# A shared expert computed for pairs of samples with seven block products in place of eight

## The edit

The shared expert leaves the walk over one sample's tiles. Samples go in pairs (a, b). Gate and up of both samples for 128 hidden units form a 2x2 block product (gate/up by input halves, times input halves by samples), and it is computed with seven block products in place of eight. These use sums of the weight blocks (`combined`) and differences of the two samples' inputs (`tx`), which are split into high and low parts as well. Partial sums are copied out of PSUM by ScalarE while the same bank goes on adding, and VectorE adds the pieces. The combined and split weights are prepared during the walks of samples 0 and 1, stored to DRAM, and loaded for each tile of each pair into two buffers (896 KB) and three (256 KB, down). The pair's eight tiles come after the 16 own tiles of sample 1 (pair 0) and of samples 2, 4 and 6 (pairs 1 to 3).

```diff
-TILES = (SWIGLU_TILES, (TOP_K + 1) * GEGLU_TILES)
-OWN = (SWIGLU_TILES, TOP_K * GEGLU_TILES)
-def is_shared(layer, j):
-    return layer == GEGLU and j % 3 == 2
+TILES = (SWIGLU_TILES, TOP_K * GEGLU_TILES)
+PAIRS = BATCH // 2
+PRODUCTS = 7
+PART_G1, PART_U0, PART_U1, PART_S1, PART_S2, PART_S3, PART_S4 = range(PRODUCTS)
+SIDES_W = PRODUCTS * P
+T1, T2, T3, T4 = range(4)
+T_ORDER = (T1, T2, T4, T3)
+PREPARE_FROM = 13
...
-        shared_hi = sb("shared_hi", [P, GEGLU_TILES // CHUNK, CHUNK * TILE_W], F32R)
-        shared_lo = sb("shared_lo", [P, GEGLU_TILES // CHUNK, CHUNK * TILE_W], F32R)
+        shared_raw = raw_chunk[:, RAW_SLOTS, :].rearrange("p (h w) -> p h w", w=TILE_W)
+        sides = sb("sides", [P, 2, 2, SIDES_W], F32R)
+        downs = sb("downs", [P, 3, 2, DIM], F32R)
+        sides_kept = nc.dram_tensor("sides_kept", (GEGLU_TILES, P, 2, SIDES_W), F32).ap()
+        downs_kept = nc.dram_tensor("downs_kept", (GEGLU_TILES, P, 2, DIM), F32).ap()
+        combined = sb("combined", [P, 4, P])
+        tx_hi = sb("tx_hi", [P, 4, TOKENS], F32R)
+        tx_lo = sb("tx_lo", [P, 4, TOKENS], F32R)
...
+            def load_pair(pair, start, end):
+                for t in range(start, end):
+                    g = first_tile_of_pair(pair) + t
+                    if g == 0:
+                        for i in range(2):
+                            sp.wait_ge(sides_stored[i], 16 * GEGLU_TILES // 2)
+                            sp.wait_ge(downs_stored[i], 16 * GEGLU_TILES // 2)
+                    wait(sp, p4_done, g - 1)
+                    sp.dma_start(sides[:, g % 2].bitcast(F32), sides_kept[t]).then_inc(sides_landed[g % 2], 16)
+                    wait(sp, pair_down_done[0], g - 2)
+                    sp.dma_start(downs[:, g % 3].bitcast(F32), downs_kept[t]).then_inc(downs_landed[g % 3], 16)
...
+            load_geglu(0, 0, 8)
+            load_geglu(1, 0, 8)
+            load_geglu(2, 0, 2)
+            load_pair(0, 0, 2)
+            load_geglu(2, 2, 4)
+            load_pair(0, 2, 8)
...
+            def pair_tile(pair, t):
+                g = first_tile_of_pair(pair) + t
+                a, b = 2 * pair, 2 * pair + 1
+                prior = 1 if pair == 0 else a
+                (a_hi, a_lo), (b_hi, b_lo) = x_parts(a), x_parts(b)
+                chain, fifth_bank, second_bank = ps_first[:, t % 2, :], ps_second[:, 0, :], ps_second[:, 1, :]
+                def product(bank, part, x_hi, x_lo, start, stop):
+                    at = part * P
+                    w_hi, w_lo = sides[:, g % 2, 0, at:at + P], sides[:, g % 2, 1, at:at + P]
+                    onto = not start
+                    pe.matmul(bank, w_hi, x_hi, start=start, stop=False, skip_group_check=onto)
+                    pe.matmul(bank, w_hi, x_lo, start=False, stop=False, skip_group_check=onto)
+                    return pe.matmul(bank, w_lo, x_hi, start=False, stop=stop, skip_group_check=onto)
+                def down(n):
+                    if t > 0:
+                        pair_down(g - 1, *((1, 0), (1, 1), (0, 0), (0, 1))[n])
+                    elif n < 2:
+                        down_half(GEGLU, prior, TILES[GEGLU] - 1, n)
+                pe.wait_ge(sides_landed[g % 2], 16 * (g // 2 + 1))
+                if t == 0:
+                    pe.wait_ge(xs_lo_done, CT * sample_no(GEGLU, b) + CT)
+                    pe.wait_ge(tx_lo_done, 4 * (pair + 1))
+                if t < 2:
+                    pe.wait_ge(gated_done, tile_no(GEGLU, prior, TILES[GEGLU] - 2 + t) + 1)
+                else:
+                    pe.wait_ge(gelu_a_done, g - 1)
+                product(chain, PART_U0, a_hi[:, 0, :], a_lo[:, 0, :], True, True).then_inc(p1_done, 1)
+                if t == 0:
+                    pe.wait_ge(hidden_done, tile_no(GEGLU, prior, TILES[GEGLU] - 2) + 1)
+                else:
+                    pe.wait_ge(up_b_done, g)
+                product(fifth_bank, PART_S1, tx_hi[:, T1, :], tx_lo[:, T1, :], True, True).then_inc(p5_done, 1)
+                if t == 0:
+                    pe.wait_ge(hidden_done, tile_no(GEGLU, prior, TILES[GEGLU] - 1) + 1)
+                else:
+                    pe.wait_ge(up_a_done, g)
+                product(second_bank, PART_U1, a_hi[:, 1, :], a_lo[:, 1, :], True, True).then_inc(p2_done, 1)
+                pe.wait_ge(s1_kept, g + 1)
+                product(chain, PART_S2, tx_hi[:, T2, :], tx_lo[:, T2, :], False, True).then_inc(p6_done, 1)
+                pe.wait_ge(s5_kept, g + 1)
+                product(fifth_bank, PART_S4, b_hi[:, 1, :], b_lo[:, 1, :], False, True).then_inc(p3_done, 1)
+                down(0)
+                pe.wait_ge(s2_kept, g + 1)
+                product(chain, PART_S3, tx_hi[:, T3, :], tx_lo[:, T3, :], False, True).then_inc(p7_done, 1)
+                down(1)
+                down(2)
+                pe.wait_ge(s3_kept, g + 1)
+                product(chain, PART_G1, tx_hi[:, T4, :], tx_lo[:, T4, :], False, True).then_inc(p4_done, 1)
+                down(3)
...
+            def pair_walk(pair, then):
+                for t in range(GEGLU_TILES):
+                    pair_tile(pair, t)
+                hidden_products(GEGLU, then, None, 0)
+                g = first_tile_of_pair(pair) + GEGLU_TILES - 1
+                for side in (1, 0):
+                    for m in range(CT):
+                        pair_down(g, side, m)
...
+            def keep_shared(t):
+                act.wait_ge(shared_lo_done, t + 1)
+                act.dma_start(sides_kept[t], sides[:, t % 2].bitcast(F32)).then_inc(sides_stored[t % 2], 16)
+                act.dma_start(downs_kept[t], downs[:, t % 2].bitcast(F32)).then_inc(downs_stored[t % 2], 16)
...
+            def pair_tile(pair, t):
+                g = first_tile_of_pair(pair) + t
+                prior = 1 if pair == 0 else 2 * pair
+                chain, fifth_bank = ps_first[:, t % 2, :], ps_second[:, 0, :]
+                act.wait_ge(p1_done, g + 1)
+                if t < 2:
+                    act.wait_ge(hid_lo_done, tile_no(GEGLU, prior, TILES[GEGLU] - 2 + t) + 1)
+                wait(act, pair_lo_done[0], g - 1)
+                keep(hidden[:, t % 2, :], chain, s1_kept)
+                act.wait_ge(p5_done, g + 1)
+                wait(act, gate_b_done, g)
+                keep(fifth[:, :], fifth_bank, s5_kept)
+                if t > 0:
+                    split_pair_hidden(g - 1, 1)
+                    split_pair_hidden(g - 1, 0)
+                act.wait_ge(p6_done, g + 1)
+                wait(act, pair_lo_done[1], g)
+                keep(hidden[:, 2, :], chain, s2_kept)
+                act.wait_ge(p7_done, g + 1)
+                if t == 0:
+                    act.wait_ge(hidden_done, tile_no(GEGLU, prior, TILES[GEGLU]))
+                wait(act, pair_hidden_done[1], g)
+                keep(gated[:, 1, :], chain, s3_kept)
+                act.wait_ge(gate_b_done, g + 1)
+                act.activation(gated[:, 1, :], gated[:, 1, :], ACT.Gelu_apprx_tanh).then_inc(gelu_b_done, 1)
+                act.wait_ge(p4_done, g + 1)
+                wait(act, pair_hidden_done[0], g)
+                act.activation(gated[:, 0, :], chain, ACT.Gelu_apprx_tanh).then_inc(gelu_a_done, 1)
...
+            def own_walk(b):
+                pair = b // 2
+                steps = (1, 4, 7, 10) if b == 0 else (3, 9, 13, 14) if b % 2 == 0 else ()
+                for j in range(TILES[GEGLU]):
+                    i = TILES[GEGLU] * b + j - PREPARE_FROM
+                    activate(GEGLU, b, None, j)
...
+                    split_hidden(GEGLU, b, j)
+                    if j - 1 in steps:
+                        split_tx(pair, steps.index(j - 1))
+                    coming = ahead(GEGLU, b, b % 2, j, 2)
+                    if coming:
+                        split_weights(*coming)
+                    if b < 2 and i > 0 and i % 2 == 1 and i // 2 < GEGLU_TILES:
+                        split_shared(i // 2)
+                    if b < 2 and i > 1 and i % 2 == 0 and i // 2 <= GEGLU_TILES:
+                        keep_shared(i // 2 - 1)
...
+            def combine_shared(t):
+                dve.wait_ge(shared_landed[t % CHUNK], 16 * (t // CHUNK + 1))
+                g0, g1, u0, u1 = (shared_raw[:, t % CHUNK, k * P:(k + 1) * P] for k in range(4))
+                s1, s2, s3, s4 = (combined[:, k, :] for k in range(4))
+                dve.tensor_tensor(s1, g0, g1, ALU.add).then_inc(combined_step, 1)
+                dve.tensor_tensor(s3, u0, g0, ALU.subtract).then_inc(combined_step, 1)
+                dve.wait_ge(combined_step, 4 * t + 2)
+                dve.tensor_tensor(s2, s1, u0, ALU.subtract).then_inc(combined_step, 1)
+                dve.wait_ge(combined_step, 4 * t + 3)
+                dve.tensor_tensor(s4, u1, s2, ALU.subtract).then_inc(combined_step, 1)
...
+            def make_tx(pair, step):
+                a, b = 2 * pair, 2 * pair + 1
+                to, other = tx[:, step % 2, :], tx[:, 1 - step % 2, :]
```

(203 more changed lines are left out.)

263 lines of the change are left out of this document (163 added, 100 removed).

## The program it belongs to

```python
def _gemma_mlp(x, gate_w, up_w, down_w):
    g = jnp.einsum('bsh,hi->bsi', x, gate_w)          # 256 -> 1024
    u = jnp.einsum('bsh,hi->bsi', x, up_w)
    return jnp.einsum('bsi,ih->bsh', jax.nn.gelu(g, approximate=True) * u, down_w)
# per sample: its 2 experts of highest weight (weights w, sel), and one shared expert for all samples
out = sum over the two chosen e of  w_e * _gemma_mlp(x, skill_gate[e], skill_up[e], skill_down[e])
out = out + _gemma_mlp(x, shared_gate, shared_up, shared_down)
x = x + out
```

## Baseline

| | |
|---|---|
| device time, median of 3 | 984.06 us |
| the profiled execution's own time | 984.81 us |
| its span in the profile | 982.2 us |
| TensorE busy, matmuls | 976.7 us (99%), 4324 |
| VectorE busy | 584.3 us (59%) |
| ScalarE busy | 452.7 us (46%) |
| granted TensorE clock | 1.00 (full) throughout |
| one matmul from start to end, mean | 389 ns (the next one starts before that end) |
| the chain that ended last | TensorE 98%, VectorE 1% |
| TensorE's waits in all, listed | 1.0, 0.8, 0.2 and 0.2 us |
| data moved | 78.21 MB, mean 80 GB/s |

### Its profile

How to read it: one execution, slowest core, us unless ns; L and a number is a source line. 1 busy time by engine, 2 the same in 40 slices (tenths; PEclk the granted TensorE clock), 3 DMA queues, 4 the chain that set the end, 5 groups by cost and what they waited for, 6 DMA issues and landing times.

```text
span 982.2 us, 11828 instructions
## 1 busy us (share of the span) xinstructions
PE 976.7 (99%) x4324; PEld 808.5 (82%) x4324; DVE 584.3 (59%) x834; ACT 452.7 (46%) x715; POOL 0.2 (0%) x4
## 2 busy tenths in 40 slices
PE   9999999999999999999999999999999999999998
PEld 7888888888888888888888888888888888888886
DVE  5887877776555555555555555555455555555554
ACT  5555555454444444344444444444444434444442
POOL 0000000000000000000000000000000000000000
PEclk9999999999999999999999999999999999999999
DMA  9522222222212111211112211111211122121101
GB/s 345 208 96 86 76 97 85 83 91 73 89 65 85 65 65 65 86 65 65 64 62 81 67 69 56 65 64 65 86 65 65 65 86 64 65 65 65 33 1 43
DMA packets 18102, 78.21 MB, mean 80 GB/s; under 512 B 3072, under 2 KB 3968, under 8 KB 18048
## 3 DMA queue, kind: packets, MB, share of 16 engines
q1 hardware_dynamic: 17904, 77.45, 22.9%
q10 hardware_dynamic: 144, 0.05, 0.0%
HBM read 73.29 MB, written 4.19 MB: 79 GB/s over the span
## 4 chain that ended last, share of the span: by engine, by line
PE 98%; DVE 1%; ACT 0%; DMA 0%; issue 0%
PE ps_first L368 10%; PE ps_out L368 10%; PE ps_second L370 10%; PE ps_first L370 10%; PE ps_first L369 10%; PE ps_out L370 10%; PE ps_out L369 10%; PE ps_second L369 10%; PE ps_second L368 10%; PE ps_mix L368 2%; PE ps_mix L370 2%; PE ps_mix L369 2%; PE ps_first L467 1%; DMA params<-params_in 0%; PE ps_mix L474 0%; DVE hidden L891 0%
## 5 line engine op out<-in xcount | busy, mean ns | idle before, releaser
L675 ACT ACTIVATE hidden_hi<-hidden 128x512 fp32r<-128x512 f32 x224 | 141.7, 632 | 337.6 <-DVE hidden L887 201.6
L808 DVE TENSOR_TENSOR hidden_lo<-hidden,hidden_hi 128x512 fp32r<-128x512 f32 x224 | 155.1, 692 | 156.5 <-ACT hidden_hi L675 156.5
L887 DVE SCALAR_TENSOR_TENSOR hidden<-ps_second,top_w,gated 128x512 f32<-128x512 f32 x128 | 96.0, 750 | 160.3 <-PE ps_second L370 159.2
L666 ACT ACTIVATE gated<-ps_first 128x512 f32<-128x512 f32 x192 | 114.7, 597 | 158.8 <-PE ps_first L370 158.8
L808 DVE TENSOR_TENSOR ring_lo<-raw,ring_hi 128x768 fp32r<-128x768 f32 (+1 forms) x162 | 153.3, 947 | 6.3 <-ACT ring_hi L643 0.6
L643 ACT ACTIVATE ring_hi<-raw 128x768 fp32r<-128x768 f32 x159 | 132.3, 832 | 0.0
L368 PE MATMUL ps_out<-hidden_hi,ring_hi 128*128 128x512 f32 x320 | 124.6, 389 | 0.1
L369 PE MATMUL ps_out<-hidden_lo,ring_hi 128*128 128x512 f32 x320 | 124.5, 389 | 0.0
L370 PE MATMUL ps_out<-hidden_hi,ring_lo 128*128 128x512 f32 x320 | 124.5, 389 | 0.0
L368 PE MATMUL ps_first<-xs_hi,ring_hi 128*128 128x512 f32 x318 | 123.9, 390 | 0.2 <-DVE ring_lo L808 0.2
L369 PE MATMUL ps_first<-xs_lo,ring_hi 128*128 128x512 f32 x318 | 123.7, 389 | 0.0
(11 more groups left out here) (125 smaller groups left out, 1240.4 us busy)
## 6 DMA issues: line engine op xcount, KB each, us to landing
raw<-geglu_w_in SPq DMA_DIRECT2D x64, 768.0 KB, 4.3
raw<-swiglu_w_in SPq DMA_DIRECT2D x15, 768.0 KB, 4.4
out<-x SPq DMA_DIRECT2D x7, 512.0 KB, 2.9
raw<-shared_w_in SPq DMA_DIRECT2D x4, 768.0 KB, 4.3
x<-x_in SPq DMA_DIRECT2D x1, 2560.0 KB, 13.3
raw<-mix_w_in SPq DMA_DIRECT2D x4, 256.0 KB, 4.9
raw<-mix_w_in SPq DMA_DIRECT2D x2, 512.0 KB, 5.6
x<-x_in SPq DMA_DIRECT2D x2, 512.0 KB, 8.1
```

What stands on the lines that cost most here:

```text
L666: act.activation(gated[:, j % 2, :], ps_first[:, j % 2, :], ACT.Gelu_apprx_tanh)\
L675: act.activation(hidden_hi[:, j % 2, :], hidden[:, j % 2, :], ACT.Copy).then_inc(hid_hi_done, 1)
L808: return dve.tensor_tensor(out_lo, whole, hi.bitcast(F32), ALU.subtract)
L887: last = dve.scalar_tensor_tensor(out=to, in0=second, scalar=top_w[:, b, k:k + 1], in1=gate, op0=ALU.mult, op1=ALU.mult)
```

## Expected

TensorE was taken to bound the kernel, 976.7 us busy in 4324 matmuls. The terms summed as 984.1 - 21.7 + 9.0 + 1.4 + 10.8 + 3.5 = 987.1 us; predicted 987 us, range 974 to 996.

## Timing with the edit

Change in run time: +1.2%.

The kernel after takes 996.09 us, the median of 4 runs (995.13 to 997.61), against 984.05 us for the kernel before on the same chip. The ratio is 1.0124, with a 95% interval of 1.0112 to 1.0136, so the change makes it slower by 12.0 us. The profiled execution took 997.61 us, with a span of 995.8 us, 13.6 us over the span before; of the four it is the longest.

The account below looks back on a forecast made before the run.

Parts of the forecast that it names:

- The saving: On TensorE, a pair's shared tile takes 33 matmuls instead of 36; over 32 pair tiles 96 matmuls go, 21.7 us.
- The waits ahead of pairs 1 to 3: Before pairs 1 to 3 the last input difference is split late, ending 3.6 us late; three times, 10.8 us.
- Pair 0's load behind the last store: Pair 0 loads from DRAM only after the last store; both take about 10.5 us, issued some 7 us before: 3.5 us.
- the restart: On TensorE after a wait: the first matmul took 0.50 us and not 0.23, so 0.27 us is added.
- Waits inside the pair tiles: First down product, due at 3.39 us, waits for sample b's hidden split: about 0.32 us in 28 tiles, 9.0 us.
- the four first tiles: With fewer down products there, the last product waits for a copy, 0.35 us each: 1.4 us.
- The strongest way to the other side: Short operations overlap: waits inside pair tiles vanish, those ahead of pairs halve, about 972 us; faster by over 0.2%: 0.40.

## Afterwards

### Why the prediction came out on the right side and much too small

The main cause of the measured 12.0 us: ahead of three of the four pairs TensorE waited 4.06 us for the rest of the last input difference, and that idle time halved its clock for about the next 5 to 6 us of matmuls. With the differences made one tile earlier, and nothing else changed, the kernel took 979.5 us and not 996.1: these waits and what follows them cost 16.6 us, more than the whole loss. Without them the seven products pay, by 4.6 us against the kernel before, and by 9.6 us with one more reordering, of ScalarE's work inside the pair tiles.

The prediction was 987 us in a range of 974 to 996. The measured 996.09 us lies just outside, and the loss is four times the one forecast. Point by point:

- **The saving.** It said that 96 matmuls of 0.226 us go, 21.7 us. The count is 4228 after 4324, and at full clock the distance between starts is still 0.227. Right.
- **The waits ahead of pairs 1 to 3.** It took 3.6 us each for the last input difference to come through ScalarE's and VectorE's queues. The queue and its order are those of the trace, and the wait was 4.06 us. The queue began 0.3 us after the pair was due and not 0.4 us before, mostly because making the difference (0.69 us on VectorE, from 441.69 us) also sits in front of the last hidden value (from 442.30 us). It then ran 0.25 us shorter than the sum of its operations, which overlap. Right in mechanism, 12.2 us and not 10.8.
- **What follows the waits: the step that failed.** The sum charged TensorE for the idle time ahead of the pairs alone and took every later matmul at 0.226 us, so the cost of a wait to the clock stood at nothing. In the trace the granted clock fell from 1.00 to 0.50 in the wait, which are its levels of 2.4 and 1.2 GHz, and matmuls were then 0.427 us apart. When 17 matmuls with no use filled each of the three waits, the clock stayed at 1.00 there and the kernel took 989.4 us, 6.7 us less. The Trainium skill, "TensorE: Matmul & The Clock Gate", section "What's actually happening", describes this: half rate is the default and activity releases it. The trace agrees, with 0.50 behind 4 us of idleness. The same page of the Trainium skill, section "Wait — 56ns, not 53.3ns?", gives 426.7 ns from start to start at half rate for 512 columns, and the trace shows 427. At full rate it gives 215.7 ns and the trace 227, so here the measurement decides. The prediction had a trace with the clock at 1.00 throughout and did not ask what the waits that it forecast would do to it.
- **Pair 0's load behind the last store.** It said 3.5 us, from 10.5 us for the last store and the first load together (4.3 us for 768 KB would scale to 11.5). They took 9.3 us, from the store's issue at 298.36 us to the product at 307.70; the wait was 2.4 us, and 4.1 us with the half clock and the restart, the 0.11 us that the first matmul after a wait takes more before the next one starts. With the preparation moved two tiles earlier this wait vanished, which confirms the store as its cause, but the total did not move (996.2 us): 1.0 us was given back in the tiles with preparation, and why the rest did not show stays open.
- **Waits inside the pair tiles: a term too large.** It said 0.32 us in 28 tiles, 9.0 us; the trace shows 0.165 us, 4.6 us. With ScalarE splitting sample b's hidden values before it copied the fifth partial sum, and nothing else changed, the kernel took 992.0 us, 4.1 us less. The place and the reason were right. The size was not, because the restart was priced wrongly: the 0.50 us that it took from the trace of the kernel before is the own duration of the first matmul after a wait, to be set against the usual 0.389 us, and not against the distance of 0.227 between starts. A restart costs 0.11 us, not 0.27. Likewise 0.28 us and not 0.35 in the four first tiles.
- **What was left out.** The splits and sums of the shared weights stand in VectorE's queue ahead of the hidden values of samples 0 and 1. The page had shown VectorE with room, but in seven tiles with such work TensorE waited for it, 2.8 us in all. Another 0.3 us was lost in a tile just before, and 1.0 us after pair 0, where the next weights' split stands behind the adding up of two samples' outputs.

Against the forecast of 987 us the terms as measured come to 4.7 us less inside the pair tiles, 6.7 more for the half clock, 1.4 more ahead of the pairs, 0.6 more at pair 0 and 4.1 more for what was left out: 8.1 of the 9.0 us missed. That the term that was too large hid most of the missing half clock, and kept the error from being larger, is luck.

The strongest way to the other side that was named, the waits ahead of the pairs halved and those inside gone, at 972 us, did not happen by itself, but it is near the 974.8 us that the kernel takes with both reorderings, of the input differences and of ScalarE's work.

### What to carry to other kernels

A kernel whose TensorE never waits has its clock as something to lose: a new wait of a few us is to be priced with what the matmuls behind it cost at half clock, here about half of the wait again, and either removed or, where it can't be, filled. When work is added to engines with much idle time, write out their queues in order around the few places where the bottleneck starts something new, for there a split that comes last behind three others decides, not the busy share. And in reading a restart off a trace, compare durations with durations and starts with starts.

### What the runs showed of the hardware

- A wait of 2.2 us for the load at pair 0 was also followed by the half clock: the windows view of the kernel after has it at 0.51 from 308.25 to 311.75 us. The profiled executions of three other kernels, with waits of 2.0 to 2.3 us there, show it too. In the profiled execution of the kernel with filled waits the same wait of 2.3 us was not followed by it (its mean clock is 1.00). So even such a short gap can cost it, and does not always.
- The length of the half-clock stretch varies with the same wait: behind three waits of 4.06 us in one execution the loss was 2.4, 2.7 and 2.9 us with the restart. The runs of the kernel after differ accordingly: 995.13 us at a mean clock of 0.993, 997.61 us at 0.988.
- A transfer of 896 KB, DRAM to SBUF, landed in 4.6 us, hardly more than the 4.4 us of one of 768 KB; none of the later loads of a pair held TensorE up.
